# Zeroing three PSUM banks of node sums on ScalarE in place of TensorE

## What was changed

`new_windows` on ScalarE, after it has copied banks 1 to 3, waits for that copy and writes zeros over the 3 x 260 columns; only this second instruction now signals `acc_copied`. `gather_up` issues its three products with zeros in the first turn alone.

```diff
@@ new_windows(j), ScalarE
                 act.activation(nodes[:, ds(base[0] * AC + AC, (HG - 1) * AC)].rearrange("p (s a) -> p s a", s=HG - 1),
-                               ps[:, 512:2048].rearrange("p (s a) -> p s a", s=HG - 1)[:, :, 0:AC], ACT.Copy).then_inc(sem("acc_copied"), 1)
+                               ps[:, 512:2048].rearrange("p (s a) -> p s a", s=HG - 1)[:, :, 0:AC], ACT.Copy).then_inc(sem("sums_read"), 1)
+                act.wait_ge(sem("sums_read"), j + 1)
+                act.activation(ps[:, 512:2048].rearrange("p (s a) -> p s a", s=HG - 1)[:, :, 0:AC],
+                               zeros[:, :].unsqueeze(1).broadcast_to([P, HG - 1, AC]), ACT.Copy).then_inc(sem("acc_copied"), 1)
@@ gather_up, TensorE
-            def gather_up(j, place, width):
-
-                for g in range(1, HG):
-                    pe.matmul(bank(g, 0, width), zeros[:, 0:P], zeros[:, 0:width], start=True, stop=False, skip_group_check=True)
+            def gather_up(j, place):
+
+                if j == 0:
+                    for g in range(1, HG):
+                        pe.matmul(bank(g, 0, AC), zeros[:, 0:P], zeros[:, 0:AC], start=True, stop=False, skip_group_check=True)
@@ its call
-                    gather_up(i - LAG, place, AC if known and i == LAG else 4)
+                    gather_up(i - LAG, place)
```

## The program it belongs to

```python
alpha = jnp.sum(q[dst] * k[src], axis=-1) / jnp.sqrt(jnp.float32(C))
amax = jax.ops.segment_max(alpha, dst, num_segments=N)
a = jnp.exp(alpha - amax[dst])
denom = jax.ops.segment_sum(a, dst, num_segments=N) + 1e-16
wv = jax.ops.segment_sum(a[:, :, None] * v[src], dst, num_segments=N)
out = wv / denom[:, :, None]
```

## The kernel as it stood

| | before |
|---|---|
| time, median of 3 runs | 2659.16 us (2657.05 to 2659.45) |
| profiled execution, its own time | 2654.23 us |
| span of its profile | 2652.5 us |
| TensorE busy | 2404.0 us (91%) |
| VectorE busy | 2042.0 us (77%) |
| ScalarE busy | 1348.7 us (51%) |
| GpSimd busy | 920.3 us (35%) |
| chain that ended last | TensorE 78%, VectorE 15%, issue 3%, ScalarE 1% |

### Profiler output for the unedited kernel

One profiled execution on the slowest core, in us unless ns is written; L12 is line 12 of the kernel. 1 busy time (PEld: TensorE's weight loads), 2 busy tenths in 40 slices (PEclk: granted clock), 3 DMA queues, 4 the chain that ended last, 5 costly groups with the idle time before them and its releaser, 6 DMA issues.

```text
span 2652.5 us, 40569 instructions
## 1 busy us (share of the span) xinstructions
PE 2404.0 (91%) x13040; PEld 2025.8 (76%) x13040; DVE 2042.0 (77%) x3437; ACT 1348.7 (51%) x2549; POOL 920.3 (35%) x890
## 2 busy tenths in 40 slices
PE   6478996898999999999989999759999999999998
PEld 4357775677877777777777777559888888888898
DVE  6897454889989889889889899667666666666665
ACT  5421110455666656666666566555455555554553
POOL 0250003776666666666666667200000000000000
PEclk9698998999999999999999999879999999999999
DMA  5130456877777777677777677410000000000000
GB/s 151 41 121 23 141 164 203 242 225 214 214 207 215 215 209 210 211 213 215 210 215 211 206 214 209 139 40 15 17 17 17 9 17 17 17 17 15 15 9 12
DMA packets 186670, 336.17 MB, mean 127 GB/s; under 512 B 28104, under 2 KB 125680, under 8 KB 186438
## 3 DMA queue, kind: packets, MB, share of 16 engines
q0 software_dynamic: 67104, 219.09, 27.1%
q1 hardware_dynamic: 119366, 114.51, 14.6%
HBM read 293.82 MB, written 40.48 MB: 126 GB/s over the span
## 4 chain that ended last, share of the span: by engine, by line
PE 78%; DVE 15%; issue 3%; ACT 1%; POOL 1%; DVEq 1%; DMA 1%; SPq 0%; ACTq 0%; POOLq 0%
PE ps L1425 20%; PE ps L1321 12%; PE ps L1435 11%; PE ps L1310 10%; PE ps L1186 5%; PE ps L1288 5%; PE ps L1281 5%; DVE ring L1774 2%; DVE ring L1829 2%; DVE rows L1522 2%; PE ps L1099 2%; PE ps L1266 2%; PE ps L1106 1%; POOL ring L837 1%; PE ps L1396 1%
## 5 line engine op out<-in xcount | busy, mean ns | idle before, releaser
L837 POOL DMA_INDIRECT ring<-kv_rows,idx x832 | 867.2, 1042 | 625.7 <-DMA kv_rows<-work 246.9
L1425 PE MATMUL ps<-f_split,e_up 128*128 128x512 f32 (+1 forms) x1664 | 501.9, 383 | 7.2 <-DVE e_low L1990 6.8
L1310 PE MATMUL ps<-nodes,ohT 128*128 x1664 | 414.7, 394 | 75.9 <-DVE ring L1774 73.1
L1310 PEld LDWEIGHTS ps<-nodes,ohT 128*128 128x128 f32 x1664 | 320.4, 195 | 143.9 <-issue 99.2
L1321 PE MATMUL ps<-ring,keys 128*128 128x260 f32 x1664 | 428.9, 402 | 0.0
L1024 ACT ACTIVATE f_more<-ps,e_rest 128x512 f32<-128x512 f32 (+1 forms) x416 | 289.6, 746 | 268.2 <-PE ps L1425 267.5
L1966 DVE TENSOR_TENSOR f_split<-f_more,f_split 128x1024 fp32r<-128x1024 f32 (+1 forms) x208 | 242.1, 1164 | 237.0 <-ACT f_split L1030 233.5
L1425 PEld LDWEIGHTS ps<-f_split,e_up 128*128 128x128 f32 x1664 | 305.9, 190 | 55.2 <-DVE e_low L1990 7.5
L1321 PEld LDWEIGHTS ps<-ring,keys 128*128 128x128 f32 x1664 | 307.5, 195 | 39.3
L1425 PE MATMUL ps<-f_split,e_low 128*128 128x512 f32 (+1 forms) x832 | 315.4, 379 | 0.0
L1435 PE MATMUL ps<-e_up,f_split 128*128 128x256 f32 x1568 | 287.5, 284 | 3.9 <-DVE nodes L1982 3.9
(11 more groups left out here) (347 smaller groups left out, 3272.3 us busy)
## 6 DMA issues: line engine op xcount, KB each, us to landing
relq<-rel_rows SPq DMA_DIRECT2D x208, 128.0 KB, 3.6
ring<-kv_rows,idx POOLq DMA_INDIRECT x832, 4.1
kv_rows<-work SPq DMA_DIRECT2D x49, 256.0 KB, 2.1
xn_rows<-nodes SPq DMA_DIRECT2D x1, 6272.0 KB, 22.4
sx_rows<-work SPq DMA_DIRECT2D x49, 128.0 KB, 1.7
nodes<-in_x_dram SPq DMA_DIRECT2D x4, 1536.0 KB
work<-in_x_dram SPq DMA_DIRECT2D x48, 128.0 KB, 2.3
m_xn<-xn_rows SPq DMA_DIRECT2D x24, 256.0 KB, 3.2
```

The source lines that it names most:

```text
L837: pool.indirect_dma_start(out=kvh(i)[:, g, 0:2 * D], out_offset=None, in_=kvD, in_offset=bass.IndirectOffsetOnAxis(ap=idx[c // KP][:, s:s ...
L1310: last = pe.matmul(ps[:, 2048 + D * g:2048 + D * (g + 1)], ohT[c % 2][:, g * P:(g + 1) * P], nodes[:, ds(win[g] * AC + HG * AC, D)], start ...
L1425: last = pe.matmul(bank(2 * l + m, 0, n * P), e_parts[l][w][:, e, i, m * P:(m + 1) * P], src_[a][:, i * QW:i * QW + n * P], start=(i == 0 ...
```

## Expected

TensorE was taken to set the pace in most turns of the edge pass; 21 us at `carries` plus 9 in the last turns minus 15 saved gives 15 us lost, with the likeliest case put at 2670 us, range 2647 to 2689.

## Timing with the edit

New time over old: 1.0038, so close to no change.

The changed kernel takes 2667.66 us (median of 8 runs, 2666.21 to 2669.91) against 2657.42 us for the kernel before, run beside it (2653.90 to 2661.03): 1.0038 times as long, interval 1.0027 to 1.0049. It is about 10 us slower.

A forecast was written before the change was run, and what follows sets the result against it.

The forecast's parts named there:

- Its mechanism: In every turn of the edge pass, a second ScalarE instruction of 0.82 us makes `acc_copied` come an estimated 0.9 us later.
- In most turns it is hidden: In most turns TensorE covers the 0.9 us delay with 1.73 us of query products and a piece of the mixing block.
- 21 us: At `carries`, every eighth turn, nothing is to spare, so nearly the whole 0.9 us lands on TensorE: about 25 x 0.85.
- 9 us: In the last eleven turns, without queries or mixing as cover, TensorE waits longer for ScalarE: 11 x 0.85 us lost.
- 12 to 17 us: Removing TensorE's three products with zeros over 207 turns gives back about 12 us, perhaps 17 where they start after a wait.

## Looking back

### Why the prediction came out right, and which of its terms did not

The forecast was 2670 us, 0.60 for slower by over 0.2%; the kernel takes 2667.66 us, 10 us or 0.38% longer than before. Its mechanism held: ScalarE's second instruction delays the signal that the banks are free, and the delay costs more than the removed products save. In most turns it is hidden, as forecast: between 560 and 1700 us TensorE waited for it directly only twice, 2.7 us together. But two of the three terms were sized wrongly, in opposite directions (21 us for 11.9 measured, 9 us for 16.5), and the time came within 3 us of the forecast because these two errors nearly cancel. That closeness is luck.

**The main cause.** The second ScalarE instruction makes the signal about 0.85 us late (its 825 ns and a short gap behind the copy), and that costs 27.7 us in all: the changed kernel against one that writes no zeros after the first turn (2667.66 against 2639.93 us). The products that it replaces had cost 17.4 us (2657.31 against 2639.93), and the difference of 10 us is the loss. By the medians the larger part of it lies in the last turns of the edge pass, which have sums alone, and the rest in the turns of `carries` (below): in its profile the changed kernel is 1.5 us ahead of the kernel before when the last six turns begin, and 9.5 us behind at the last copy. When the zeros of the last eleven turns alone were put back on TensorE, the kernel took 2651.14 us: 16.5 us less than the changed kernel and 6 us less than the kernel before. TensorE there does nothing between one turn's sums and the signal that the banks are zero, so the 825 ns of the second ScalarE instruction lie open. And the longer idle time, 1.91 us in place of 1.10 in every turn, was followed by a lower clock: 0.54 and 0.82 by turns, where it had been 1.00. The eight products of one-hot keys by weighted values of a turn then took 3.57 and 2.71 us in place of 1.99. With three idle products put into each wait the clock stayed at 1.00, and the whole kernel took 2657.18 us, 10.5 us less than the changed one. In the last six turns, 6.9 of the 11.0 us lost are the clock and 4.1 are the wait. What decides the clock of a single turn stays open: with every eighth turn alone put back, the eight products behind the same 1.91 us of idle took 1.99 us in some turns and 3.81 in another.

The Trainium skill describes the same pattern in another kernel, on the page "TensorE: Matmul & The Clock Gate", section "HAM oscillation — how this bites in real kernels": where a tile's products are shorter than the wait behind them, the clock is throttled again during the wait and the next tile starts slow. The trace agrees in part: the clock falls to 0.54 and 0.82 in these turns, but only every other turn is slow throughout, the wait of 1.91 us is not longer than the 1.99 us of products at full clock, and it is a wait for ScalarE and not for a transfer.

**The last turns were put at 9 us: too small.** The step was "11 x 0.85 = 9 us" of plain waiting. A turn's wait was sized about right, at 0.69 us, but it shows in six turns and not in eleven: the 6.6 us that TensorE waited for the copy before are six waits of 1.10 us, all in the last six turns. So the plain waiting is 4.1 us. That TensorE would run slower behind a longer wait was left out of the forecast, and the clock cost 6.9 us, though the profile before already had a granted clock of 0.50 at 1700 to 1710 us. The 16.5 us measured are 5.5 more than these 11.0: in the profiles 1.6 lie in the turns from 195 to 201, 1.1 behind the last copy, and 1.7 ahead of turn 195, where both kernels have the same code; the medians differ by 1.1 more than the profiles do.

**`carries` was put at 21 us: too large.** Every eighth turn, VectorE's `carries` waits for the signal, and TensorE for `carries`. The forecast read TensorE's 3.8 us over 24 turns as a wait in each of them, so that "nothing is to spare there". In the view of who waited for whom those 3.8 us were two waits only, one of them of 3.0 us; in the other turns TensorE had some time to spare (before, 560 to 1700 us: total in us, times, longest in us):

```profile
DVE row_box L1800 <- ACT nodes L960: 11.1, 23, 0.7
...
PE ps L1357 <- DVE row_box L1806: 3.8, 2, 3.0
```

VectorE's wait did grow by 0.83 us a turn, as forecast, but TensorE's only by (15.6 - 3.8) / 24 = 0.49 us. With these turns alone put back on TensorE the kernel took 2655.79 us, 11.9 us less than the changed one. Letting `carries` go on after the copy, while the zeros are being written, was not tried. The Trainium skill, page "PSUM — Partial Sum Buffer", section "PSUM bank collisions raise a hardware error", says that two engines must not touch the same bank and partitions at once; `carries` reads banks 1 and 3, which ScalarE would then be writing. No run here shows such a collision.

**The gain was put at 12 to 17 us: right in sum.** Without any zeros after the first turn the kernel took 17.4 us less than the kernel before, 0.084 us a turn. It is not even, though: in a turn without gaps it is 0.17 us (1.92 to 1.75 on the chain of waits), nearly three times the 0.06 us that the chain gave to the products themselves, since the products behind them also run shorter; the mean of 0.084 is smaller, so other turns get less; which ones, and why, was not looked into.

**The sum.** Each undone alone, the two parts that lose are worth 16.5 and 11.9, together 28.4 us. To undo them, the products are put back in 11 and in 26 turns, which takes back about 3 us at 0.084 a turn; the two delays by themselves come to about 31 us, some 4 more than the 27.7 us that the second ScalarE instruction costs in all. A part of this is counted twice, since two of the last turns are put back in both kernels: with every eighth turn put back the kernel takes 2.3 us less than the changed one from copy 195 to the last (62.16 against 64.48). The rest is within the intervals of these comparisons, some 2.7 to 2.9 us to each side. A kernel with both parts undone was not run; an estimate from 2639.93 us and 35 turns with products at 0.084 us is 2643 us.

### What to carry to other kernels

Moving work off a busy engine onto an idle one pays only where the idle engine's longer chain stays covered: look at the turns that lack the usual cover (the drain of a pipelined loop, a turn with an extra dependency), not at the typical turn, and move the work only in the turns that cover it. Where a change lengthens TensorE's waits between short groups of products, look at the granted clock of that stretch as well, since a lower clock can cost more than the wait (6.9 against 4.1 us here). A wait's total over many turns says little before one has looked at how many times it occurred.

### What the runs showed of the hardware that was not expected

- A small difference in idle time went with another clock in the last six turns: with 1.10 us of idle in each turn of 3.22 it held at 1.00; with 1.91 us in each turn it alternated between about 0.54 and 0.82; with 1.25 us of idle, the rest of the wait filled by six short product instructions into an unused bank, it was 1.00 again. The idle time of one turn does not fix its clock: with every eighth turn put back, turns behind 1.91 us of idle took between 1.99 and 3.81 us for the same eight products.
- Three products of four columns, with a reported busy time of 0.22 us a turn, were worth 0.084 us a turn on the average and 0.17 us in a turn without gaps.
